# The sum of the two channel tiles of x: GpSimd additions or an accumulating transfer

**Trace summary.** One profiled execution on the slowest core, in us unless ns is written; L12 is line 12 of the kernel. 1 busy time (PEld: TensorE's weight loads), 2 busy tenths in 40 slices (PEclk: granted clock), 3 DMA queues, 4 the chain that ended last, 5 costly groups with the idle time before them and its releaser, 6 DMA issues.

```text
span 268.1 us, 4281 instructions
## 1 busy us (share of the span) xinstructions
PE 261.7 (98%) x1168; PEld 190.4 (71%) x1168; DVE 223.0 (83%) x410; ACT 227.2 (85%) x517; POOL 189.5 (71%) x119
## 2 busy tenths in 40 slices
PE   7989999999999999999999999999999999999995
PEld 3556578686877868687686868768686876868763
DVE  4977888888888889888888988888898888888863
ACT  3989789798997979899797989979798997978862
POOL 1588987968687786868778587867868786775100
PEclk9999999999999999999999999999999999999999
DMA  6984546065562626455252655626264561406034
GB/s 214 253 214 80 161 165 180 17 208 156 184 173 118 157 92 204 156 180 180 102 148 110 203 158 180 181 91 163 107 202 158 178 183 79 125 1 202 2 158 159
DMA packets 17380, 40.10 MB, mean 150 GB/s; under 512 B 2654, under 2 KB 3578, under 8 KB 17214
## 3 DMA queue, kind: packets, MB, share of 16 engines
q1 hardware_dynamic: 16682, 39.53, 47.3%
q10 hardware_dynamic: 688, 0.46, 0.5%
HBM read 17.45 MB, written 16.78 MB: 128 GB/s over the span
## 4 chain that ended last, share of the span: by engine, by line
PE 95%; ACT 2%; DMA 1%; DVE 1%; issue 1%; DVEq 0%
PE psY L1074 11%; PE psY L1195 11%; PE psV L1217 8%; PE psV L1050 7%; PE psV L1051 7%; PE psV L1052 7%; PE psY L1201 5%; PE psV L1222 4%; PE psZ L1140 3%; PE psY L1217 3%; PE psX L1124 3%; PE psX L1140 3%; PE psZ L1124 3%; PE psX L1052 2%; PE psX L1051 2%; PE psX L1050 2%
## 5 line engine op out<-in xcount | busy, mean ns | idle before, releaser
L486 POOL TENSOR_TENSOR prob_lo<-prob,prob_hi 128x1024 fp32r<-128x1024 f32 x30 | 72.0, 2401 | 39.0 <-ACT prob L615 39.0
L479 POOL TENSOR_TENSOR x_lo<-x_raw,x_hi 128x1024 fp32r<-128x1024 f32 x30 | 71.9, 2397 | 13.2 <-ACT x_hi L586 11.5
L528 POOL TENSOR_TENSOR x_raw<-x_raw 128x512 f32<-128x512 f32 x28 | 36.3, 1297 | 0.0
L586 ACT CAST x_hi<-x_raw 128x1024 fp32r<-128x1024 f32 x30 | 31.1, 1036 | 0.3 <-PE psV L1179 0.2
L604 ACT ACTIVATE psX<-psX,neg_max 128x256 f32<-128x256 f32 x60 | 26.7, 445 | 3.6 <-DVE neg_max L843 2.7
L604 ACT ACTIVATE psZ<-psZ,neg_max 128x256 f32<-128x256 f32 x60 | 27.4, 468 | 0.0
L1195 PE MATMUL psY<-prob_hi,gT_hi 128*128 128x512 f32 x60 | 23.8, 397 | 0.3 <-ACT prob_hi L620 0.3
L1195 PE MATMUL psY<-prob_hi,gT_lo 128*128 128x512 f32 x60 | 23.7, 394 | 0.0
L620 ACT ACTIVATE prob_hi<-psX 128x1024 fp32r<-128x1024 f32 x16 | 16.4, 1026 | 8.5 <-PE psX L1140 8.5
L773 DVE TENSOR_REDUCE psY<-psY 32x128 f32<-32x512 f32 x30 | 20.9, 695 | 2.1
L843 DVE TENSOR_REDUCE neg_max<-psX 128x4 f32<-128x1024 f32 x15 | 18.4, 1224 | 4.5 <-PE psX L1124 4.5
(11 more groups left out here) (232 smaller groups left out, 734.1 us busy)
## 6 DMA issues: line engine op xcount, KB each, us to landing
x_raw<-x SPq DMA_DIRECT2D x30, 512.0 KB, 4.6
out<-y SPq DMA_DIRECT2D x15, 1024.0 KB, 4.1
x_edge<-x_hi SPq DMA_DIRECT2D x56, 52.0 KB
x_edge<-x_lo SPq DMA_DIRECT2D x28, 52.0 KB
x_raw<-x SPq DMA_DIRECT2D x4, 256.0 KB, 4.3
x_edge<-x_hi SPq DMA_DIRECT2D x8, 104.0 KB
out<-y SPq DMA_DIRECT2D x3, 256.0 KB, 2.0
x_edge<-x_lo SPq DMA_DIRECT2D x4, 104.0 KB
```

The source lines that it names most:

```text
L479: nc.gpsimd.tensor_tensor(x_lo[:, par, :, cols], x_raw[:, par, :, cols], x_hi[:, par, :, cols].bitcast(F32), ALU.subtract).then_inc(x_lo_r ...
L486: nc.gpsimd.tensor_tensor(prob_lo[:, h], prob[:, h], prob_hi[:, h].bitcast(F32), ALU.subtract).then_inc(prob_lo_ready, 1)
L528: nc.gpsimd.tensor_tensor(x_raw[:, par, 0, cols], x_raw[:, par, 0, cols], x_raw[:, par, 1, cols], ALU.add).then_inc(x_summed[h], 1)
L586: nc.scalar.copy(x_hi[:, par, :, cols], x_raw[:, par, :, cols]).then_inc(x_hi_ready[h], 1)
```

**Timings so far.**

| | before |
|---|---|
| median of the runs | 270.11 us |
| profiled execution, its own time | 269.78 us |
| its span | 268.1 us |
| TensorE matmul (PE) busy | 261.7 us, 98% |
| ScalarE (ACT) busy | 227.2 us, 85% |
| VectorE (DVE) busy | 223.0 us, 83% |
| GpSimd (POOL) busy | 189.5 us, 71% |
| of it the additions of line 528 | 36.3 us, 28 of them, mean 1.297 us |
| TensorE granted clock | 0.998 |
| HBM read, written | 17.45 MB, 16.78 MB |

**Reference program.**

```python
theta = einsum('bchw,kc->bkhw', x, theta_w)          # 32 channels
phi   = pool2(einsum('bchw,kc->bkhw', x, phi_w))     # 2x2 max pooling
g     = pool2(einsum('bchw,kc->bkhw', x, g_w))       # 128 channels, 2x2 max pooling
beta  = softmax(theta^T phi)                         # 1024 x 256
y     = gamma * (o_w @ (g @ beta^T)) + x
out   = y + toeplitz(inhibition_filter) @ y          # circular filter over the 256 channels
```

**Change tried.** The two additions for each image, one in front of the first half of GpSimd's work and one behind it, are replaced by one transfer for the whole image. It stands where the first of them stood. It waits until both halves are loaded, reads tile 1 of x from HBM again (512 KB) and adds it to tile 0 in x_raw. It is issued by GpSimd. ScalarE and TensorE now wait for this transfer.

```diff
-            def sum_x(i, par, h):
-
-                cols = slice(h * HALF, (h + 1) * HALF)
-                pool.wait_ge(x_loaded[h][par], 16 * (i + par))
-                nc.gpsimd.tensor_tensor(x_raw[:, par, 0, cols], x_raw[:, par, 0, cols], x_raw[:, par, 1, cols],
-                                        ALU.add).then_inc(x_summed[h], 1)
+            def sum_x(i, par):
+
+                for h in range(2):
+                    pool.wait_ge(x_loaded[h][par], 16 * (i + par))
+                pool.dma_start(x_raw[:, par, 0, :], x_v[2 * i + par][:, 1, :], accum_op=ALU.add).then_inc(x_summed[par], 16)
...
                 if has_next_but_one(i, par):
-                    sum_x(i + 1, par, 0)
+                    sum_x(i + 1, par)
                 if has_next(i, par):
                     for h in range(2):
                         prob_low(i, par, h)
                 if is_second(i, par):
                     w2_sums()
                 if has_next_but_one(i, par):
-                    sum_x(i + 1, par, 1)
                     for h in range(2):
                         x_low(i + 1, par, h)
...
             def x_high(i, par, h):
                 cols = slice(h * HALF, (h + 1) * HALF)
                 if is_mixed(i):
-                    act.wait_ge(x_summed[h], from_third(1, i, par, 1))
+                    act.wait_ge(x_summed[par], 16 * i)
...
                         if t == 0 and is_mixed(i) and h == 0:
-                            pe.wait_ge(x_summed[1], from_third(1, i, par, 1))
+                            pe.wait_ge(x_summed[par], 16 * i)
```

More of the change, by code:

```diff
@@ L544, in _ @@
             prob_low(0, 0, 0)
-            sum_x(1, 0, 0)
+            sum_x(1, 0)
             projection_difference()
             prob_low(0, 0, 1)
-            sum_x(1, 0, 1)
             x_low(1, 0, 0)
```

**Forecast.** The prediction took TensorE as the bound, at 95% of the chain of waits. A late transfer costing 0.3 us an image over 14 images adds 4 to 5 us to 270 us, giving 275 us, range 269.3 to 292.

**Effect.** Run time went up by 1.1%.

The kernel takes 272.56 us (median of 4 runs, 272.08 to 274.83) against 269.99 us for the kernel before in the same comparison. The ratio is 1.0107, with a 95% interval of 1.0079 to 1.0135: slower by about 1.1%, which is 2.9 us by the ratio and 2.6 us between the medians. Ratios here leave disturbed executions out. The profiled execution took 272.08 us, its span is 270.4 us, against 269.78 and 268.1 before.

The account below looks back on a forecast made before the run.

Parts of the forecast that it names:

- the delay that the forecast added up: Steady part, image at 130 us: transfer lands about 0.5 us late, 0.3 us an image reach TensorE, 4 to 5 us altogether.
- The additions that go away give back nothing: GpSimd, not on the chain of waits: removing 36.3 us of additions gives back almost nothing by itself.
- The path: a late sum holds ScalarE, and ScalarE holds TensorE: ScalarE's rounding delays the exponentials, with 0.19 us idle before them; their sums feed TensorE's next scores: 0.3 us an image.
- The transfer weighs like 1 MB: GpSimd's transfer reads 512 KB of HBM and the tile it adds to, estimated like 1 MB moved.
- Landing at 137.2 us, 0.5 us late, because it shares the engines with the store: Image at 130 us: transfer and 1 MB store together move 2 MB at 400 GB/s from 132 us, taking 5.2 us.
- The delay comes again for each of 14 images, 4 to 5 us: Each next transfer is issued behind the delayed work, so 0.3 us an image recurs for 14 images: 4 to 5 us.
- The other side: it moves like plain 512 KB, and its landing stays hidden: Transfer lands by 136 us, hidden under the spare 6.1 us; kernel stays at 270 us; chance 0.33 for within 0.3%.
- The sharing that the forecast counted on: From about 132 us GpSimd's transfer and SyncE's 1 MB store share the engines at 400 GB/s, 5.2 us for 2 MB.

**Why the prediction was right in direction and too high in size.**

The main cause of the slowdown is that the sum of x comes too late for ScalarE in the third and the fourth image. The transfers landed 5.2 and 8.5 us after their issue, ScalarE waited 2.45 and 2.36 us for them, and 0.7 and 1.7 us of that reached TensorE. These 2.4 us account for the whole difference of the two traces, spans of 270.4 against 268.1 us. With the transfers kept for these two images alone, and additions for the others, the kernel took 273.91 us. With all 14 transfers, but the store of the first image moved away from the fourth image's transfer, it took 271.37 us, and ScalarE waited 0.37 us for that transfer in place of 2.36. With the third image's sum by additions besides, ScalarE's wait for that sum was gone too.

The direction came out right, and the time lies in the range, but partly by luck: the delay that the forecast added up is absent where it was worked out, and the one that was measured arises in a stage that it did not look at.

- **The additions that go away give back nothing.** Right. GpSimd's busy time fell from 189.5 to 166.4 us and no image became faster.
- **The path: a late sum holds ScalarE, and ScalarE holds TensorE.** Right up to its last link. The forecast went through the exponentials and their sums, with 0.19 us of slack. In the trace the matmul that waited, for 1.50 us, waits for o_in_hi, which ScalarE makes between the rounding and the exponentials. The slack is larger as well: waits of ScalarE of 0.16 to 0.37 us cost nothing, and waits of 0.69 and 0.70 us cost 0.36 us each. Waits of 2.96 and 3.42 us in two other kernels cost more than themselves, 4.2 and 4.4 us, as TensorE's granted clock fell behind them.
- **The transfer weighs like 1 MB.** Right. By the page's shares it took 15.7% of the engines for 7.34 MB, and the plain queue 44.0% for 39.53 MB, so 2.14% against 1.11% for each MB, 1.9 times as much. Moving alone, its 512 KB took from about 134.4 to 137.5 us; at the 400 GB/s of a store this would be some 1.2 MB, an estimate.
- **Landing at 137.2 us, 0.5 us late, because it shares the engines with the store.** This step failed. It was worked out for the steady part, and there it doesn't hold: with the store issued 0.9 us behind, the transfer had the engines for itself and landed after 5.0 to 5.3 us, about 1 us early (once, with a gap of 0.73 us, after 5.8 us, still in time). The store paid, with 6.8 to 7.1 us to landing in place of 4.1.
- **The delay comes again for each of 14 images, 4 to 5 us.** This fell with the step above. Two images pay, in all 2.4 us in the trace and 2.9 us by the ratio. The schedule of the start was not looked at. There ScalarE wants the third image's sum 2.8 us after GpSimd reaches it (23.00 to 25.8 us). The fourth image's has the same 6.2 us as in the steady part, but the store follows its transfer at 0.42 us. Even where steady transfers were a little late, the delay did not come again for each image: with every store moved behind the small edge transfers, and 13 transfers, these landed after 6.1 to 7.0 us, five were late by 0.16 to 1.09 us, and the kernel took 271.27 us, against 269.96 us with the stores so moved and no transfers.
- **The other side: it moves like plain 512 KB, and its landing stays hidden.** It does not move so, but in the steady part it is hidden all the same.

The sharing that the forecast counted on is real where the store moves first. Between 40 and 43 us GpSimd's queue moved 88 packets and SyncE's 103. The Trainium skill, DMA: Bandwidth & Descriptors, section "Queues, rings and completion order", says that each DMA engine takes turns between the queues that have work, packet by packet. The trace agrees at 40 us. It does not from 134 to 137 us, where 111 packets of the transfer and none of the store moved although the store was issued at 133.81, and a store's first packet elsewhere came 0.9 us after its issue; there the measurement decides. Why a store issued second waits, while a transfer that starts second shares, is not shown by any run here.

**What to carry to other kernels.**

A transfer in place of a computation is judged by its landing against the moment its first reader wants it, in every stage. Here the steady loop had 1 us to spare, the first sum was wanted 2.4 us before it landed, and the second lost its 1 us to a store. How closely another large transfer follows decides the landing: 8.5 to 8.9 us with a 1 MB store issued 0.23 to 0.44 us behind, 5.0 to 5.8 us with one issued 0.73 to 1.17 us behind. A schedule that depends on so small a gap is fragile: in one profiled execution an issue that came 0.47 us late, in the steady loop, cost 4.2 us. Taking load off an engine that nobody waits for buys nothing, so any risk taken for it is a loss.

**What the runs showed of the hardware.**

- A transfer of GpSimd's queue starts later than one of SyncE's. From issue to first packet it took about 1.5 us (132.92 to 134.4), against 0.9 us for a store of SyncE (36.95 to 37.8). So a store issued 0.4 us behind it can move first, and one issued 0.9 us behind it doesn't. Where the store did move first, the transfer's first packet came only 2.5 us after its issue (36.53 to 39.0). That fits all gaps that were seen: with a store 0.23 to 0.44 us behind, the four transfers landed after 8.5 to 8.9 us, and with one 0.73 to 1.17 us behind, all others after 5.0 to 5.8 us.
- In the changed kernel a wait of 1.5 us at 45 us left TensorE's granted clock at 1.00. With the sums of the third and fourth image by additions and transfers from the fifth on, TensorE stood 2.85 us idle at 62 us, and the clock fell behind it. The view by stretches of that kernel (busy us of each engine with instructions, granted clock, share of the DMA engines, GB/s):

```profile
58.00:62.00 4.00, 4.00 (x22) 3.13 (x20) 3.02 (x5) 1.92 (x3) 2.42 (x2) 1.00 1.00 222
62.00:66.00 4.00, 1.15 (x4) 0.89 (x4) 1.10 (x2) 2.66 (x7) 1.99 (x2) 0.81 0.58 116
66.00:70.00 4.00, 4.00 (x16) 2.96 (x14) 2.48 (x4) 3.21 (x14) 0.83 (x1) 0.76 0.50 189
70.00:74.00 4.00, 4.00 (x20) 2.28 (x20) 3.04 (x11) 2.46 (x5) 2.77 (x2) 1.00 0.00 0
```

The matmuls behind the gap are issued 0.43 us apart (64.92, 65.51, 65.94, 66.37) in place of 0.23 us, which is the 1.2 GHz level against the 2.4 GHz one, and are back at 0.23 us from 68.0 on. Over the seven matmuls of that stretch this is some 1.4 us on top of the wait (7 times 0.2 us). Of the four executions of this kernel the two with a mean granted clock of 0.994 took 275.02 and 275.74 us, the two with 1.00 took 273.11 and 273.36. So the lower clock costs 1.4 us by the spacing and about 2 us by these times, and its mean fell in two of the four executions. It does not make the whole loss of this kernel: at the full clock it is still 3.2 to 3.5 us over the 269.9 us of the kernel before. The Trainium skill, TensorE: Matmul & The Clock Gate, section "Part 1: The HAM clock gate", names the same two levels, the lower one for an engine that has been idle.
